# Four chained conditioned layers on one core: the order of the preamble and of the first groups rearranged on all five engines

## The chip, the cores and the metric

The kernel runs on one core of one Trainium2 chip. The metric is the device time of one execution in microseconds. The kernel before has a median of 356.37 over 3 runs (354.98 to 357.11).

## The reference

x is (128, 64, 512): B = 128 batches of C = 64 channels by T = 512 samples, in float32. Four layers follow each other, each added to its input. Written for one batch b:

```
x = x + W0[s_b]^T x + bias[s_b]                       # 8 subjects, 64x64, bias per channel
x = x + x Wb^T + sc1[e_b] * (x Wt^T A1[e_b]^T B1[e_b]^T) Wp^T    # 4 experts of rank 16, on the 512 side
x = x + W2[c_b]^T x                                   # 200 conditions, 64x64
x = x + x W3^T + sc3[a_b] * (x A3[a_b]^T) B3[a_b]^T   # 8 adapters of rank 16
```

The indices s, e, c and a are inputs of shape (128,).

## The kernel before

The layers are linear, so the kernel folds weights first. n13 is the product (I + Wb^T)(I + W3^T), kept as a high and a low part in the fast format (fp32r), as every operand of the steady loop is: a part named _hi is a rounding copy by ScalarE, a part named _lo is VectorE's subtraction of it from the value. The ranks of layers 2 and 4 are folded into u_table (one entry for each of the 32 pairs of an expert and an adapter) and into r_table in DRAM. The two channel layers (W0 and W2) act on the other side and are folded into one 64x64 matrix for each batch, l_hl.

The 128 batches are 64 pairs (t), two batches on the 128 partitions, and 16 groups (h) of GP = 4 pairs (j). For one pair TensorE makes z_product (L376, x against the pair's u_sb, two copies out of u_table), twelve products of x_hl with n13 (L424, called G(t) here), two products R(t) of z_hi and z_lo with the gathered rows r_sb (L428, L429), and then l_product of the pair before (L383). channel_products (L365) make the l matrices of the next group out of w0_b and w2_b.

Each engine has its own order written out by hand, with semaphores between them. `every_group` writes groups 0 and 1 and the last two out and loops over the others.

The preamble: SyncE fetches the weights and four x. TensorE makes q, the P and U products and n13 (four times four products, `n13_product`, L346) from n3_sb and wbase_sb, to which VectorE adds the identity (L653, L661). VectorE builds u_f (L688); ScalarE writes the high parts of u_table (L540) and of P (spread_p, L529), VectorE the low parts of U (L746), a run of four. P (A1 through Wt) and N1A (A3 through I + Wb) lie in pg_f, in words of u_table that are free until it is filled. GpSimd gathers one row of W2 for each batch (w2_rows), and r_table's rows for pair j (gather_r, L862).

The bias goes through layers 2 to 4 as a rank-one term: `s` times `beta`. s is the column sum, for each batch, of the weights that act on the sample side, made by TensorE in bank[7] (column_sums, L404), with two picked parts, pick_e and pick_a, that VectorE selects by adapter (L752 to L768). ScalarE copies it out (L578), SyncE stores it in DRAM and fetches it back broadcast (fetch_s). beta is bias times (I + W2), made by GpSimd in CHUNKS = 8 chunks, a multiplication and an addition each (multiply_add, L843), then folded and turned by TensorE (L442). evacuate_out (L734) adds s times beta to the result.

Two of the waits, as the steps name them:

```
def channel_products(h, parity, part):
    need(pe, w0_ready, 2 * GP * h + GP * (part + 1))
    if part == 0:
        need(pe, w2_b_ready, h + 1)
    need(pe, l_evacuated, 2 * h + part)
```

w2_b comes from w2_low (L700), after w2_high, after the fetch of w2_f, after the store of w2_batch that waits for w2_plus_i (L682).

Of the kernel before, what the change touches and what calls it, by code (L numbers as in the profile page):

```python
# [61 lines left out]
def build(nc, xt, subjects, small, adapters, bias, w0t, w2, wbase, w3t, wt, wpt, a1t, bwt, a3t, bmt, out):  # L62
# [5 lines left out]
    with ctx:  # L68
# [20 lines left out]
        qat_sb = sb("qat_sb", [E1 * RK, E3 * RK])  # L89
        p_hl = sb("p_hl", [128, 2, KT, E1 * RK], f32r)  # L90
# [77 lines left out]
        pg_f = in_u_table(6144, KT, RANKS)  # L168
# [56 lines left out]
        def _(sp):  # L225
# [46 lines left out]
            sp.wait_ge(w2_stored, 16)  # L272
            sp.wait_ge(sum_ready, 1)
            sp.dma_start(sum_batch, sum_f).then_inc(sum_stored, 16)
            sp.wait_ge(sum_stored, 16)
# [6 lines left out]
            def group(h, parity):  # L282
                for j in range(GP):
                    t = GP * h + j
                    if j < 2 and before_end(h, 1) or before_end(h, 2):
                        need(sp, x_ready, t + 3)
                        fetch_x(t + 6, (j + 2) % GP)
                    need(sp, out_copied, t - GP + 1)
                    fetch_s(t, j)
                    if j == 0 and before_end(h, 2):  # L290
                        need(sp, w2_b_ready, h + 1)
                        fetch_w2(h + 2, parity)
                    if not isinstance(h, int) or t >= 2:
                        store(t - 2, (j + 2) % GP)
# [8 lines left out]
        def _(pe):  # L303
# [58 lines left out]
            pe.wait_ge(pg_f_ready, 2)  # L362
            accumulate(bank[4][:, 0:RANKS], lambda k: ones[:, :], lambda k: pg_f[:, k, :]).then_inc(v_done, 1)

# [28 lines left out]
            for m in range(1, KT):  # L393
                n13_product(m)
            pe.wait_ge(pick_e_ready, 1)
            nc.tensor.matmul(bank[5][:, 0:B], qat_sb[:, :], pick_e[0:64, :], start=True, stop=True).then_inc(picked_done, 1)
            pe.wait_ge(n13_ready, 1)
            z_product(0, 0, 0)
            pe.wait_ge(u_f_ready, KT)
            channel_products(0, 0, 0)  # L400
            channel_products(0, 0, 1)
            pe.wait_ge(n13_ready, KT)
# [11 lines left out]
            def group(h, parity):  # L414
                for j in range(GP):
# [6 lines left out]
                    for k in range(KT):  # L422
                        for xp, np_ in ((0, 0), (0, 1), (1, 0)):
                            nc.tensor.matmul(g_ps[even][:, :], x_hl[j][:, k, xp, :], n13[:, k, np_, :],  # L424
                                             start=(k == 0 and xp == 0 and np_ == 0), stop=False)
                    need(pe, r_loaded[parity * GP + j], 16 * group_use(h, parity))
# [22 lines left out]
        def _(act):  # L449
# [62 lines left out]
            first_subjects = [load_subjects(0, j) for j in range(GP)]  # L512
            act.wait_ge(combo_ready, 1)
# [10 lines left out]
            for j in range(GP):  # L524
                pair_w0(first_subjects[j], 0, j)
# [10 lines left out]
            act.wait_ge(v_done, 1)  # L536
            act.wait_ge(p_ready, 1)
# [4 lines left out]
            spread_p(0)  # L542
            spread_p(1)
            w2_high(0, 0)
            act.wait_ge(u_table_ready, 3 * KT)
            gather_u(first_combos[0], 0, 0)
            n13_high(1)
            x_high(1, 1, 1)
            n13_high(2)
            gather_u(first_combos[1], 1, 1)  # L550
            x_high(2, 2, 1)
            n13_high(3)
            z_swap(0, 0)
            l_high(0, 0)
            w2_high(1, 1)
            for j in range(GP):
                pair_w0(load_subjects(1, j), 1, j)

            def group(h, parity):
                for j in range(GP):  # L560
# [5 lines left out]
                    if j < GP - 1 or before_end(h, 1):  # L566
                        z_swap(t + 1, 1 - even)
                    if j < 1 or before_end(h, 1):
# [19 lines left out]
        def _(dve):  # L588
# [48 lines left out]
            for hl in range(2):  # L637
                for b in range(2):
                    rows = slice(64 * hl + RB * b, 64 * hl + RB * b + RB)
                    nc.vector.tensor_scalar(r_of_a[rows, :], a_by_pair[rows, :, b], r_row[rows, 1:2], r_row[rows, 0:1],  # L640
                                            ALU.mult, ALU.add).then_inc(r_row_ready, 1)
            dve.wait_ge(r_row_ready, 11)
# [7 lines left out]
            dve.wait_ge(loaded["w3t"], 16)  # L650
            for k in range(KT):
                diag = slice(128 * k, 128 * k + 128)
                nc.vector.tensor_tensor(n3_sb[:, k, diag], n3_sb[:, k, diag], ident[:, :], ALU.add).then_inc(n3_ready, 1)  # L653
# [28 lines left out]
            nc.vector.tensor_scalar(w2_rows[:, 0:C * C:C + 1], w2_rows[:, 0:C * C:C + 1], 1.0, None, ALU.add).then_inc(w2_plus_i, 1)  # L682
            dve.wait_ge(pg_done, 2)
# [8 lines left out]
            dve.wait_ge(p_hi_ready, 1)  # L692
            dve.wait_ge(pg_f_ready, 2)
            minus_hi(p_hl[:, 1, :, :], pg_f[:, :, 0:E1 * RK], p_hl[:, 0, :, :]).then_inc(p_ready, 1)
# [47 lines left out]
            x_low(0, 0)  # L742
            for m in range(KT):
# [3 lines left out]
            dve.wait_ge(w0_table_ready, 1)  # L747
            nc.vector.memset(l_sb[:, :, :], 0.0).then_inc(zeroed, 1)
# [3 lines left out]
            dve.wait_ge(v_done, 1)  # L752
            nc.vector.tensor_tensor(v_pick[0:64, 0:64], bank[4][0:64, 0:E1 * RK], ident[0:64, 0:64], ALU.mult).then_inc(v_ready, 1)
            dve.wait_ge(v_ready, 1)
            nc.vector.reduce_sum(v1_col[0:64, :], v_pick[0:64, 0:64], axis=AXIS_X).then_inc(v_ready, 1)
            dve.wait_ge(v_ready, 2)
            nc.vector.tensor_scalar(pick_e[0:64, :], adapters_sb[0:64, 0, :], place_f[0:64, 1:2], v1_col[0:64, 0:1],
                                    ALU.is_equal, ALU.mult).then_inc(pick_e_ready, 1)
            nc.vector.tensor_tensor(v_pick[:, :], bank[4][:, E1 * RK:RANKS], ident[:, :], ALU.mult).then_inc(v_ready, 1)
            dve.wait_ge(v_ready, 3)  # L760
            nc.vector.reduce_sum(v3_col[:, :], v_pick[:, :], axis=AXIS_X).then_inc(v_ready, 1)
            n13_low(2)
            x_low(2, 2)
            n13_low(3)
            dve.wait_ge(v_ready, 4)
            dve.wait_ge(own_a_ready, 1)
            dve.wait_ge(picked_done, 1)
            nc.vector.scalar_tensor_tensor(pick_a[:, :], bank[5][:, 0:B], v3_col[:, 0:1], own_a[:, :], ALU.add, ALU.mult  # L768
                                           ).then_inc(pick_a_ready, 1)
            z_sum(0, 0)  # L770
            dve.wait_ge(zeroed, 1)
            evacuate_l(0, 0)
            evacuate_l(0, 1)
            l_low(0, 0)
            w2_low(1, 1)
# [9 lines left out]
            def group(h, parity):  # L785
                for j in range(GP):
                    t = GP * h + j
                    even = j % 2
                    if isinstance(h, int) and t == 2:
                        turn_beta()  # L790
                    if not isinstance(h, int) or t >= 2:
# [4 lines left out]
                    if j < GP - 1 or before_end(h, 1):  # L796
                        z_sum(t + 1, 1 - even)
                    if j < 1 or before_end(h, 1):
                        x_low(t + 3, (j + 3) % GP)
                    if j in (1, 2) and before_end(h, 1):  # L800
                        evacuate_l(h + 1, j - 1)
                    if j == 3 and before_end(h, 1):
# [10 lines left out]
        def _(pool):  # L813
# [54 lines left out]
            for j in range(GP):  # L868
                list_r(j, j)
            pool.wait_ge(r_at_ready, GP)  # L870
# [3 lines left out]
            pool.wait_ge(bias_gathered, 16)  # L874
            pool.wait_ge(w2_plus_i, 1)
            for chunk in range(6):
                multiply_add(chunk)
            pool.wait_ge(beta_step, 11)
# [8 lines left out]
            z_mask(0, 0)  # L887

            def group(h, parity):
                for j in range(GP):  # L890
# [11 lines left out]
                    if isinstance(h, int) and t == 0:  # L902
                        for chunk in range(6, CHUNKS):
                            multiply_add(chunk)
# [41 lines left out]
```

## Time and profile before

| what | us |
|---|---|
| median of 3 runs | 356.37 (354.98 to 357.11) |
| profiled execution, its time | 358.09 |
| profiled execution, its span | 355.8 |
| mean granted clock of TensorE | 0.989 |
| issue of fetch_x(6) and fetch_x(7) on SyncE, behind the sum's store | 0.34 and 0.62 |
| fetches of w2_f for groups 0 and 1: first issue; ScalarE's w2_high of group 0 starts | 32.64; 40.98 |
| subtraction of P's high part (256 elements) on VectorE | 0.41 |
| ScalarE's wait for w0 up to 23.52 | 18.4 |

PE is TensorE, PEld its weight loads, DVE VectorE, ACT ScalarE, POOL GpSimd, SP SyncE. Times within the execution count from the start of the span. The span is shorter than the time of the execution by what lies around it.

### The profile page before, as it was taken

How to read it: one execution, taken by the hardware profiler on the slowest of the kernel's cores; microseconds unless marked ns; L12 is line 12 of the kernel's file. 1: busy time of each engine (PE TensorE's matmuls, PEld its weight loads, DVE VectorE, ACT ScalarE, POOL GpSimd, SP SyncE). 2: the span in 40 equal slices, each digit the busy share in tenths (PEclk: the TensorE clock that was granted, in tenths of full speed). 3: DMA queues.
4: the chain of work that ended last, by engine and by line, in shares of the span. 5: the costliest groups of instructions: out<-in, count | busy, mean ns of one | idle time of the engine just before them, and what ended most of it. 6: DMA issues, size and time to landing. Idle time of an engine off the chain costs nothing.

```text
span 355.8 us, 7609 instructions
## 1 busy us (share of the span) xinstructions
PE 341.8 (96%) x1588; PEld 273.0 (77%) x1588; DVE 246.8 (69%) x493; ACT 227.1 (64%) x632; POOL 190.4 (54%) x288
## 2 busy tenths in 40 slices
PE   7899957989999999999999999999999999999994
PEld 7835444868888888888888888888888888888883
DVE  2566982477778677777777777777777777777643
ACT  1023934667868677777777777777777777776640
POOL 1204994846555656565556565656565555555420
PEclk9999987999999999999999999999999999999999
DMA  7997761499888878897888888988888888876532
GB/s 196 412 362 179 140 236 28 133 284 287 246 252 250 242 239 261 241 251 246 231 266 215 274 216 268 234 252 235 251 257 240 255 240 256 241 228 207 178 119 89
DMA packets 53378, 82.16 MB, mean 231 GB/s; under 512 B 22497, under 2 KB 22882, under 8 KB 52722
## 3 DMA queue, kind: packets, MB, share of 16 engines
q1 hardware_dynamic: 47760, 62.68, 59.8%
q0 software_dynamic: 5296, 18.91, 18.0%
q10 hardware_dynamic: 306, 0.39, 0.4%
q8 instruction: 6, 0.10, 0.1%
q14 instruction: 10, 0.08, 0.1%
HBM read 62.03 MB, written 19.92 MB: 230 GB/s over the span
## 4 chain that ended last, share of the span: by engine, by line
PE 85%; DVE 7%; DMA 4%; issue 2%; SPq 1%; ACTq 1%; ACT 1%
PE bank L424 47%; PE bank L389 12%; PE bank L306 10%; PE bank L428 4%; PE bank L429 4%; PE bank L371 2%; DVE u_table L590 2%; DMA s_sb<-sum_batch 2%; PE bank L321 2%; DMA u_table<-wpt 1%; PE bank L340 1%; PE bank L360 1%; PE bank L409 1%; ACTq L456 1%; DVE x_hl L590 1%
## 5 line engine op out<-in xcount | busy, mean ns | idle before, releaser
L424 PE MATMUL bank<-n,x_hl 128*128 128x512 f32 x768 | 190.9, 398 | 0.0
L424 PEld LDWEIGHTS bank<-n,x_hl 128*128 128x128 f32 x768 | 141.3, 190 | 29.2
L883 POOL TENSOR_TENSOR zs<-zw 128x128 f32<-128x128 f32 x64 | 45.8, 716 | 111.5 <-DVE zw L728 111.4
L738 DVE SCALAR_TENSOR_TENSOR out_sb<-s_sb,beta_cols,bank 128x512 f32<-128x512 f32 x64 | 47.8, 747 | 64.3 <-issue 46.5
L863 POOL DMA_INDIRECT r_sb<-r_table,r_at x64 | 65.8, 1028 | 22.8 <-DMA r_table<-out_sb 12.9
L389 PE MATMUL bank<-g_hl,l_hl 128*128 128x512 f32 x192 | 54.5, 392 | 0.8 <-DVE g_hl L590 0.8
L472 ACT CAST w_b<-w_table 128x64 fp32r x128 | 24.8, 243 | 43.3 <-issue 43.3
L590 DVE TENSOR_TENSOR x_hl<-x_f,x_hl 128x512 fp32r<-128x512 f32 x64 | 49.3, 770 | 2.6 <-ACT x_hl L489 1.1
L590 DVE TENSOR_TENSOR g_hl<-bank,g_hl 128x512 fp32r<-128x512 f32 x64 | 43.7, 684 | 7.7 <-ACT g_hl L502 7.7
L502 ACT CAST g_hl<-bank 128x512 fp32r<-128x512 f32 x64 | 37.3, 583 | 15.9 <-PE bank L429 15.7
L466 ACT CAST u_sb<-u_table 128x256 fp32r x128 | 45.5, 403 | 0.7 <-DVE u_table L590 0.4
L885 POOL TENSOR_TENSOR zm<-zs,own_half 128x128 f32<-128x128 f32 x64 | 40.7, 635 | 5.0
L389 PEld LDWEIGHTS bank<-g_hl,l_hl 128*128 128x128 f32 x192 | 36.0, 188 | 9.6 <-issue 1.2
L306 PE MATMUL bank<-x_hl,u_sb 128*128 128x256 f32 x256 | 41.0, 282 | 0.0
L489 ACT CAST x_hl<-x_f 128x512 fp32r<-128x512 f32 x64 | 39.7, 621 | 1.5
L306 PEld LDWEIGHTS bank<-x_hl,u_sb 128*128 128x128 f32 x256 | 37.2, 189 | 2.8
L493 ACT COPY zx<-bank 64x256 f32<-64x256 f32 x64 | 23.7, 370 | 19.9 <-PE bank L306 18.6
L428 PE MATMUL bank<-r_sb,z_hi 128*128 128x512 f32 x64 | 25.4, 398 | 3.0 <-DVE z_lo L590 3.0
L711 DVE TENSOR_REDUCE l_sb<-bank 64x128 f32<-64x256 f32 x64 | 26.8, 418 | 1.1 <-PE bank L371 0.7
L728 DVE TENSOR_TENSOR zw<-bank,zx 128x256 f32<-128x256 f32 x64 | 26.7, 417 | 0.5 <-ACT zx L494 0.5
L429 PE MATMUL bank<-r_sb,z_lo 128*128 128x512 f32 x64 | 25.3, 395 | 0.0
L494 ACT COPY zx<-bank 64x256 f32<-64x256 f32 x64 | 23.4, 365 | 0.7
(110 smaller groups left out, 296.5 us busy)
## 6 DMA issues: line engine op xcount, KB each, us to landing
x_f<-xt SPq DMA_DIRECT2D x64, 256.0 KB, 3.5
s_sb<-sum_batch SPq DMA_DIRECT2D x128, 128.0 KB, 3.4
out<-out_sb SPq DMA_DIRECT2D x64, 256.0 KB, 4.4
w_f<-w_batch SPq DMA_DIRECT2D x32, 128.0 KB
w_batch<-w_rows SPq DMA_DIRECT2D x1, 1792.0 KB, 7.5
u_table<-wpt SPq DMA_DIRECT2D x2, 512.0 KB, 6.1
wbase_sb<-wbase SPq DMA_DIRECT2D x1, 1024.0 KB, 9.2
n_sb<-w3t SPq DMA_DIRECT2D x1, 1024.0 KB, 11.4
```

Source lines behind the costliest of these rows:

```text
L306: last = nc.tensor.matmul(dst, lhs(k), rhs(k), start=(k == 0), stop=(k == KT - 1), **flags)
L389: last = nc.tensor.matmul(out_ps[even][:, :], l_hl[parity][:, lp, j, :], g_hl[even][:, gp, :], start=(lp == 0 and gp == 0), stop=(lp == 1))
L424: nc.tensor.matmul(g_ps[even][:, :], x_hl[j][:, k, xp, :], n13[:, k, np_, :], start=(k == 0 and xp == 0 and np_ == 0), stop=False)
L428: nc.tensor.matmul(g_ps[even][:, :], z_hi[even][:, :], r_sb[parity * GP + j], start=False, stop=False)
L429: nc.tensor.matmul(g_ps[even][:, :], z_lo[even][:, :], r_sb[parity * GP + j], start=False, stop=True).then_inc(g_done, 1)
L466: nc.scalar.copy(u_sb[even][:, :, :, b, :], u_table[:, bass.ds(combos[b], 1), :, :, :].rearrange("p o k h r -> p (o k) h r")).then_inc(u_r ...
L489: nc.scalar.copy(x_hl[j][:, :, 0, :], x_f[j][:, :, :]).then_inc(x_hi_ready, 1)
L590: return nc.vector.tensor_tensor(out_lo, value, hi.bitcast(f32), ALU.subtract)
L738: nc.vector.scalar_tensor_tensor(out_sb[slot], s_sb[slot][:, :], beta_cols[:, bass.ds(t, 1)], out_ps[even][:, :], ALU.mult, ALU.add).then_ ...
L863: nc.gpsimd.indirect_dma_start(r_sb[parity * GP + j].bitcast(f32), None, r_table, bass.IndirectOffsetOnAxis(ap=r_at[j][:, 0:1], axis=0)).t ...
L883: nc.gpsimd.tensor_tensor(zs[even][:, :], zw[even][:, 0:128], zw[even][:, 128:256], ALU.add).then_inc(zs_ready, 1)
L885: nc.gpsimd.tensor_tensor(zm[even][:, :], zs[even][:, :], own_half[:, :], ALU.mult).then_inc(zm_ready, 1)
```

## The change

No arithmetic is added or removed. Operations are put at other places in the order of their engines: the bias chunks on GpSimd, the picks, the ones product and the picked coupling, the copies of w0_b for group 1 with the loads of their indices, the fetches of x(6) and x(7), the additions to n3_sb, the P subtraction, the clearing of l_sb, the evacuations of l, and the first evacuation of out. pg_f gets a buffer of its own.

```diff
+        pg_f = sb("pg_f", [128, KT, RANKS])
-        pg_f = in_u_table(6144, KT, RANKS)

# sync
             sp.dma_start(w2_batch[FIRST:B, :], w2_rows[FIRST:B, :]).then_inc(w2_stored, 16)
-            sp.wait_ge(w2_stored, 16)
+            for t in range(GP + 2, 2 * GP):
+                sp.wait_ge(x_ready, t - GP + 1)
+                fetch_x(t, t - GP)
             sp.wait_ge(sum_ready, 1)
             sp.dma_start(sum_batch, sum_f).then_inc(sum_stored, 16)
+            sp.wait_ge(w2_stored, 16)
             sp.wait_ge(sum_stored, 16)
...
-                    if j < 2 and before_end(h, 1) or before_end(h, 2):
+                    if (j < 2 and before_end(h, 1) or before_end(h, 2)) and (not isinstance(h, int) or t >= 2):

# tensor
-            pe.wait_ge(pg_f_ready, 2)
-            accumulate(bank[4][:, 0:RANKS], lambda k: ones[:, :], lambda k: pg_f[:, k, :]).then_inc(v_done, 1)
...
-            for m in range(1, KT):
-                n13_product(m)
-            pe.wait_ge(pick_e_ready, 1)
-            nc.tensor.matmul(bank[5][:, 0:B], qat_sb[:, :], pick_e[0:64, :], start=True, stop=True).then_inc(picked_done, 1)
+            n13_product(1)
+            n13_product(2)
+            pe.wait_ge(u_f_ready, KT)
+            channel_products(0, 0, 0)
+            n13_product(3)
             pe.wait_ge(n13_ready, 1)
             z_product(0, 0, 0)
-            pe.wait_ge(u_f_ready, KT)
-            channel_products(0, 0, 0)
+            pe.wait_ge(pg_f_ready, 2)
+            accumulate(bank[4][:, 0:RANKS], lambda k: ones[:, :], lambda k: pg_f[:, k, :]).then_inc(v_done, 1)
             channel_products(0, 0, 1)
-            pe.wait_ge(n13_ready, KT)
+
+            def picked_coupling():
+                pe.wait_ge(pick_e_ready, 1)
+                nc.tensor.matmul(bank[5][:, 0:B], qat_sb[:, :], pick_e[0:64, :], start=True, stop=True).then_inc(picked_done, 1)
...
                     for k in range(KT):
+                        if isinstance(h, int) and t == 0:
+                            pe.wait_ge(n13_ready, k + 1)
...
+                    if isinstance(h, int) and t == 0:
+                        picked_coupling()
                     need(pe, r_loaded[parity * GP + j], 16 * group_use(h, parity))

# scalar
             first_subjects = [load_subjects(0, j) for j in range(GP)]
+            second_subjects = [load_subjects(1, j) for j in range(GP)]
...
             act.wait_ge(w0_table_ready, 1)
-            for j in range(GP):
-                pair_w0(first_subjects[j], 0, j)
             act.wait_ge(pg_f_ready, 2)
...
-            act.wait_ge(v_done, 1)
-            act.wait_ge(p_ready, 1)
+            act.wait_ge(p_hi_ready, 1)
+            spread_p(0)
             for m in range(KT):
...
-            spread_p(0)
+            act.wait_ge(p_ready, 1)
             spread_p(1)
             w2_high(0, 0)
+            for j in range(GP):
+                pair_w0(first_subjects[j], 0, j)
             act.wait_ge(u_table_ready, 3 * KT)
             gather_u(first_combos[0], 0, 0)
             n13_high(1)
             x_high(1, 1, 1)
+            gather_u(first_combos[1], 1, 1)
             n13_high(2)
-            gather_u(first_combos[1], 1, 1)
             x_high(2, 2, 1)
+            for j in range(GP):
+                pair_w0(second_subjects[j], 1, j)
             n13_high(3)
             z_swap(0, 0)
-            l_high(0, 0)
             w2_high(1, 1)
-            for j in range(GP):
-                pair_w0(load_subjects(1, j), 1, j)
...
                         z_swap(t + 1, 1 - even)
+                    if isinstance(h, int) and t == 0:
+                        l_high(0, 0)

# vector
+            dve.wait_ge(loaded["w3t"], 16)
+            for k in range(KT):
+                diag = slice(128 * k, 128 * k + 128)
+                nc.vector.tensor_tensor(n3_sb[:, k, diag], n3_sb[:, k, diag], ident[:, :], ALU.add).then_inc(n3_ready, 1)
             dve.wait_ge(r_row_ready, 11)
             for hl in range(2):
...
             nc.vector.tensor_scalar(own_a[:, :], adapters_sb[:, 1, :], place_f[:, 0:1], None, ALU.is_equal).then_inc(own_a_ready, 1)
 
-            dve.wait_ge(loaded["w3t"], 16)
-            for k in range(KT):
-                diag = slice(128 * k, 128 * k + 128)
-                nc.vector.tensor_tensor(n3_sb[:, k, diag], n3_sb[:, k, diag], ident[:, :], ALU.add).then_inc(n3_ready, 1)
...
+            dve.wait_ge(w0_table_ready, 1)
+            nc.vector.memset(l_sb[:, :, :], 0.0).then_inc(zeroed, 1)
             dve.wait_ge(pg_done, 2)
...
                 ).then_inc(u_f_ready, 1)
-            dve.wait_ge(p_hi_ready, 1)
-            dve.wait_ge(pg_f_ready, 2)
-            minus_hi(p_hl[:, 1, :, :], pg_f[:, :, 0:E1 * RK], p_hl[:, 0, :, :]).then_inc(p_ready, 1)
+                if m == 0:
+                    dve.wait_ge(p_hi_ready, 1)
+                    dve.wait_ge(pg_f_ready, 2)
+                    minus_hi(p_hl[:, 1, :, :], pg_f[:, :, 0:E1 * RK], p_hl[:, 0, :, :]).then_inc(p_ready, 1)
...
             n13_low(0)
-            x_low(0, 0)
             for m in range(KT):
...
-            dve.wait_ge(w0_table_ready, 1)
-            nc.vector.memset(l_sb[:, :, :], 0.0).then_inc(zeroed, 1)
+            x_low(0, 0)
             w2_low(0, 0)
             n13_low(1)
             x_low(1, 1)
...
             n13_low(2)
+            dve.wait_ge(zeroed, 1)
+            evacuate_l(0, 0)
             x_low(2, 2)
             n13_low(3)
...
             z_sum(0, 0)
-            dve.wait_ge(zeroed, 1)
-            evacuate_l(0, 0)
-            evacuate_l(0, 1)
-            l_low(0, 0)
-            w2_low(1, 1)
+
+            def pick_e_rows():
+                dve.wait_ge(v_done, 1)
+                nc.vector.tensor_tensor(v_pick[0:64, 0:64], bank[4][0:64, 0:E1 * RK], ident[0:64, 0:64], ALU.mult).then_inc(v_ready, 1)
+                dve.wait_ge(v_ready, 1)
+                nc.vector.reduce_sum(v1_col[0:64, :], v_pick[0:64, 0:64], axis=AXIS_X).then_inc(v_ready, 1)
+                dve.wait_ge(v_ready, 2)
+                nc.vector.tensor_scalar(pick_e[0:64, :], adapters_sb[0:64, 0, :], place_f[0:64, 1:2], v1_col[0:64, 0:1],
+                                        ALU.is_equal, ALU.mult).then_inc(pick_e_ready, 1)
+                nc.vector.tensor_tensor(v_pick[:, :], bank[4][:, E1 * RK:RANKS], ident[:, :], ALU.mult).then_inc(v_ready, 1)
+
+            def pick_a_rows():
+                dve.wait_ge(v_ready, 3)
+                nc.vector.reduce_sum(v3_col[:, :], v_pick[:, :], axis=AXIS_X).then_inc(v_ready, 1)
+                dve.wait_ge(v_ready, 4)
+                dve.wait_ge(own_a_ready, 1)
+                dve.wait_ge(picked_done, 1)
+                nc.vector.scalar_tensor_tensor(pick_a[:, :], bank[5][:, 0:B], v3_col[:, 0:1], own_a[:, :], ALU.add, ALU.mult
+                                               ).then_inc(pick_a_ready, 1)
+
+            pick_e_rows()
...
-                    if isinstance(h, int) and t == 2:
-                        turn_beta()
-                    if not isinstance(h, int) or t >= 2:
+                    if not isinstance(h, int) or t >= 3:
                         evacuate_out(t - 2, even, (j + 2) % GP, h if j < 2 else h + 1)
...
+                    if isinstance(h, int) and t == 0:
+                        pick_a_rows()
+                        evacuate_l(0, 1)
+                        l_low(0, 0)
+                        w2_low(1, 1)
                     if j < 1 or before_end(h, 1):
                         x_low(t + 3, (j + 3) % GP)
                     if j in (1, 2) and before_end(h, 1):
                         evacuate_l(h + 1, j - 1)
+                    if isinstance(h, int) and t == 2:
+                        turn_beta()
+                        evacuate_out(0, 0, 0, 1)

# gpsimd
+            pool.wait_ge(bias_gathered, 16)
+            pool.wait_ge(w2_plus_i, 1)
+            for chunk in range(2):
+                multiply_add(chunk)
             pool.wait_ge(r_at_ready, GP)
             pool.wait_ge(table_stored, 16 * TABLE_PARTS)
             for j in range(GP):
                 gather_r(0, j)
-            pool.wait_ge(bias_gathered, 16)
-            pool.wait_ge(w2_plus_i, 1)
-            for chunk in range(6):
-                multiply_add(chunk)
-            pool.wait_ge(beta_step, 11)
+                multiply_add(2 + j)
...
             z_mask(0, 0)
+            multiply_add(6)
...
-                        for chunk in range(6, CHUNKS):
-                            multiply_add(chunk)
+                        multiply_add(7)
                         fold_beta()
```

## Rows read from the trace of the kernel before

**Rows 1.** The page, part 1: busy time, share of the span, instructions.

```profile
PE 341.8 (96%) x1588; PEld 273.0 (77%) x1588; DVE 246.8 (69%) x493; ACT 227.1 (64%) x632; POOL 190.4 (54%) x288
```

**Rows 2.** Stretches, TensorE: stretch, us, busy (instructions), granted clock, DMA share, GB/s.

```profile
44.99:46.22 1.23, 0.00 (x1) 1.00 0.47 42
47.61:49.98 2.37, 0.00 (x0) 1.00 1.01 408
50.77:55.27 4.50, 4.50 (x14) 0.62 0.17 69
55.27:57.17 1.90, 0.01 (x2) 1.00 0.00 0
57.87:61.21 3.34, 3.34 (x10) 0.50 0.02 5
```

**Rows 3.** Waits between 12 and 85 us: total, times, longest.

```profile
PE bank L428 <- DVE z_lo L590: 3.0, 3, 1.9
...
PE bank L371 <- DVE l_sb L711: 2.4, 1, 2.4
...
PE bank L396 <- DVE pick_e L757: 1.2, 1, 1.2
...
PE bank L340 <- DVE n_sb L653: 0.6, 1, 0.6
```

**Rows 4.** Timeline of TensorE: start, us, engine, line, operation, count.

```profile
33.13 1.57 PE L306 MATMUL bank<-u_table,ones 128*128 128x192 f32 x8
...
34.53 10.46 PE L306 MATMUL bank<-n_sb,wbase_sb 128*128 128x512 f32 x24
...
62.23 1.12 PE L412 MATMUL bank<-out_sb,pick_a 128*128 128x512 f32 x2
...
63.91 2.96 PE L424 MATMUL bank<-n,x_hl 128*128 128x512 f32 x12
```

**Rows 5.** Timeline of VectorE and GpSimd, from 27 to 63 us.

```profile
27.83 0.23 DVE L682 TENSOR_SCALAR w_rows<-w_rows 128x64 f32<-128x64 f32 x1
...
32.15 0.95 POOL L863 DMA_INDIRECT r_sb<-r_table,r_at  x1 [0.30 <-issue]
...
34.77 0.68 DVE L590 TENSOR_TENSOR x_hl<-x_f,x_hl 128x512 fp32r<-128x512 f32 x1
...
35.38 6.45 DVE L590 TENSOR_TENSOR u_table<-s_sb,u_table 128x512 fp32r<-128x512 f32 x4
...
36.77 1.38 POOL L837 TENSOR_TENSOR beta_prod<-w_rows,bias_rows 128x512 f32<-128x512 f32 x1
...
38.23 1.61 POOL L848 TENSOR_TENSOR beta_sum<-beta_sum,beta_prod 128x512 f32<-128x512 f32 x1
...
42.30 1.22 DVE L590 TENSOR_TENSOR w_b<-w_f,w_b 128x512 fp32r<-128x512 f32 x1
...
45.38 0.79 DVE L757 TENSOR_SCALAR pick_e<-adapters_sb,place_f,v_col 64x128 f32<-64x128 int32 x1
...
50.50 0.86 DVE L711 TENSOR_REDUCE l_sb<-bank 64x128 f32<-64x256 f32 x2 [0.66 <-PE bank L371]
...
51.58 0.46 POOL L883 TENSOR_TENSOR zs<-zw 128x128 f32<-128x128 f32 x1
...
61.72 1.27 POOL L848 TENSOR_TENSOR beta_sum<-beta_sum,beta_prod 128x512 f32<-128x512 f32 x1
```

**Rows 6.** Timeline of ScalarE: high parts of U, then P.

```profile
34.73 2.18 ACT L540 CAST u_table<-s_sb 128x512 fp32r<-128x512 f32 x4 [3.96 <-PE bank L306]
...
36.81 4.25 ACT L531 CAST u_table<-p_hl 128x512 fp32r<-128x512 f32 x8
```

**Rows 7.** The chain that ended last, from the sum's copy to out(1).

```profile
63.39 0.60 ACT wbase_sb L578
...
70.19 5.64 DMA s_sb<-sum_batch
...
75.85 0.75 DVE out_sb L738
```

More of the change, by code:

```diff
@@ L751, in _ @@
             x_low(1, 1)
[L752 to L758, printed above, removed]
@@ L759, in _ @@
-            nc.vector.tensor_tensor(v_pick[:, :], bank[4][:, E1 * RK:RANKS], ident[:, :], ALU.mult).then_inc(v_ready, 1)
-            dve.wait_ge(v_ready, 3)
-            nc.vector.reduce_sum(v3_col[:, :], v_pick[:, :], axis=AXIS_X).then_inc(v_ready, 1)
             n13_low(2)
+            dve.wait_ge(zeroed, 1)
+            evacuate_l(0, 0)
             x_low(2, 2)
             n13_low(3)
-            dve.wait_ge(v_ready, 4)
-            dve.wait_ge(own_a_ready, 1)
-            dve.wait_ge(picked_done, 1)
@@ L768, in _ @@
-            nc.vector.scalar_tensor_tensor(pick_a[:, :], bank[5][:, 0:B], v3_col[:, 0:1], own_a[:, :], ALU.add, ALU.mult
-                                           ).then_inc(pick_a_ready, 1)
-            z_sum(0, 0)
-            dve.wait_ge(zeroed, 1)
-            evacuate_l(0, 0)
-            evacuate_l(0, 1)
-            l_low(0, 0)
-            w2_low(1, 1)
+            z_sum(0, 0)
+            def pick_e_rows():
[7 more added lines that the diff above has]
+                nc.vector.tensor_tensor(v_pick[:, :], bank[4][:, E1 * RK:RANKS], ident[:, :], ALU.mult).then_inc(v_ready, 1)
```

## The prediction

> **What bounds the kernel now.** The profiled execution took 358.09 us, of which 355.8 is span; the median of the runs shown is 356.37. I make every sum in the span and subtract the difference from the median. The page's first part comes first: TensorE is busy 96% of the span [rows 1], so from the steady groups on the end is set by TensorE, and a microsecond taken from the preamble comes off the end as long as no other engine or transfer takes over. So the question is what TensorE loses before the steady groups, and the other views are read for that. The table of stretches shows three idle ones, 1.23, 2.37 and 1.90 us, and two in which it is busy at a granted clock of 0.62 and 0.50 [rows 2]. Its waits name what came last: pick_e of VectorE, l_sb (its second channel product), and z_lo three times, 3.0 us with the longest 1.9, the one in rows 2; the other two make 1.1; an early one on n_sb is 0.6 [rows 3].
>
> What that adds up to: idle 1.23 + 2.37 + 1.90 + 1.1 + 0.6 = 7.2. Twelve products of one pair take 2.96 at full clock [rows 4] and 4.50 in the slowed stretch: 1.5. The eight column-sum products took 3.34 and would take 8 x 2.96 / 12 = 1.97: 1.4. Together **10.1 us** is the most that a better order of this stretch can give.
>
> **The change part by part.**
>
> *The identity added to n3_sb ahead of r_rows.* Five small VectorE operations stood between the landing of w3t and the first addition; they go behind it. TensorE's next product waited 0.6 for it [rows 3] and then ran without a gap to 44.99 [rows 4]. All of this arrives some 0.57 earlier. The moved r_rows feed only r_at, which GpSimd used 13 us later.
>
> *Pick and sum products.* The product of ones with pg_f (1.57) leaves its place ahead of n13 and now fills time behind z_product(0) [rows 4]; nothing of it is saved, but n13_product(1) starts 1.4 earlier, at 33.13 - 0.57 = 32.6. Two n13 products are 2 x 10.46 / 3 = 7.0, so TensorE comes to channel_products(0,0,0) at 39.5. The picked coupling goes behind G(0), my name for the twelve n-by-x products of pair 0. Its pick_e (0.79, the longest of its VectorE steps) [rows 5] then lies under G(0): the idle 1.23 goes. So does the idle 2.37: it came because evacuate_l(0,0) stood behind the picks, and it now stands ahead of them.
>
> *The new wait.* channel_products(0,0,0) now stands ahead of n13_product(3), and it wants w2_b_ready. Everything queued behind it on TensorE waits: n13(3), z, G(0). On VectorE w2_low comes behind four u_table subtractions and x_low(0). The u_table run began at 35.38. Ahead of it x_low (spaced 0.6) and the P subtraction with its gap (0.41 and about 0.5) go away, the 0.57 is added, and the P subtraction comes in between the u_f sums, which costs about 0.25: it starts at 34.2. The price of the run is the open one. With GpSimd multiplying all the time the four take 6.45, 1.6 each, and w2_low 1.22; a subtraction of the same size with GpSimd not multiplying takes 0.68 [rows 5]. Free: 34.2 + 5 x 0.62 + 0.95 = 38.3, where 0.62 is my estimate of the spacing of such operations under overlap and 0.95 that of w2_low undisturbed (midway from 0.68 to 1.22), so no wait at all. Contended throughout: 34.2 + 6.45 + 0.95 + 1.22 = 42.8, a wait of 3.3; x_low is taken midway here too. GpSimd now alternates a gather (0.95 + 0.30) with a chunk (1.38 + 1.61), so it multiplies 3.0 of each 4.25 us, 70%. I take 38.3 + 0.70 x 4.5 = 41.4, a wait of **1.9**, bounds 0 and 3.3.
>
> VectorE alternates with GpSimd there: 1.6 is about one operation of each, and GpSimd's add goes from 1.27 alone to 1.61 [rows 5]. The Trainium skill, SBUF — State Buffer, section "SBUF: two separate sides", says that a VectorE operation with two SBUF inputs and a GpSimd operation that reads SBUF hold a shared port by turns, the other blocked; the trace agrees (0.68 alone, 1.6 beside), and the rule speaks against starting the chunks at once when w2_plus_i comes, for the P subtraction then meets them.
>
> That meeting: chunks 0 and 1 run from 27.3 to about 31.1 and the only VectorE operation with two SBUF inputs there is the P subtraction. It costs 0 to 1.3 in front of u_f sums 1 to 3, of which TensorE's n13(2) needs only the second: hidden on TensorE, and within the bounds of the wait above. GpSimd's total: two chunks fewer remain between the table's landing and z_mask(0), 31.0 + 4 x 4.25 = 48.0 instead of 51.5 [rows 5], and z_mask(0) has until TensorE ends G(0), at about 50.5.
>
> *ScalarE.* Its eight P copies (4.25) are split around the four U copies (2.18) [rows 6] and no longer wait for the ones product; w2_high comes at about 37 and pair_w0 by 39, ahead of w2_low, so they do not price the new wait. The first store of w2_batch needs w2_plus_i, which moves with the 0.57; its fetches were issued from 32.6 and ScalarE found them landed at 41.0 (table of the profile before). Loading the register values of group 1 at the start lies in ScalarE's idle time (18.4 us up to 23.5) and costs nothing; in the old place these loads and copies held z_high(0) and with it TensorE for the 1.90. That idle stretch goes, and with the three long gaps the reason for the slowed clock goes too.
>
> *SyncE.* Two x fetches stand ahead of the sum's store instead of between it and the s fetches; their issues cost 0.34 and 0.62 there, and w2_stored is long over by then. After the sum's copy, out(1) waits for s: the transfer takes 5.64. Sum row to out(1) is now 11.9 (63.99 to 75.85) [rows 7]. It should be 1 to 2 less. What is late next is the serial chain behind the picked coupling: pick_a, evacuate_l(0,1) (0.86) [rows 5], l_high, l_low, w2_low(1,1), about 3.7 free and 5 contended, against 4.7 of TensorE work (one R pair, the column sums, two picked sums of 1.1) [rows 4]. I keep 0.6 of waits for this and for s, bounds 0 and 2.
>
> *The rest.* pg_f in its own home removes a hazard; the same copies are made, so its cost is zero beyond what is said. memset of l_sb (0.5) falls in VectorE's idle time before the P products. evacuate_out(0) goes behind x_low and evacuate_l in its pair: nothing reads it sooner.
>
> **Sum.** 10.1 - 1.9 - 0.6 = 7.6. The profiled execution would be 350.5, the median 356.37 - 7.6 = **348.8**.
>
> **The rivals.**
>
> *The clock falls in the new gap.* In rows 2 the clock was low after the gap of 2.37 and again after that of 1.90, and stayed full after 1.23. A gap of 1.9 at the new place could do it again: n13_product(3), 3.5 us, would take up to 1.7 longer. Against it: the work on both sides of this gap is dense. 348.8 + 1.7 = 350.5, up to 352 with the contended 3.3. The Trainium skill, TensorE: Matmul & The Clock Gate, Part 1, says that TensorE's clock is gated down to 1.2 GHz after idling; the trace agrees with its 0.50, and by this rule alone the time is that of this rival.
>
> *The chain behind the picked coupling takes over.* If contention holds l_low and w2_low(1,1), or s(1) lands no sooner relative to the groups, TensorE waits again ahead of channel_products(1) or R(3), where it now waits 0.9: 3 to 4 us more than my 0.6. 352.5.
>
> *Nothing reaches the end.* If the steady groups were paced by transfers, they would give the lead back: 356. Their TensorE share of 96% speaks against it.
>
> *Slower.* w2_low comes very late, because the fetch of w2_f from w2_batch lands late beside the gathers. It decides from the point at which the wait before n13(3) reaches 1.9 + 7.6 = 9.5, w2_b_ready at 49.0; at 52 the time is 359. The fetches were taken at 41.0 without a wait, 8 us before that point.
>
> **How the numbers follow.** Forecast 0.47 (its own range 347.3 to 350), clock 0.27, chain 0.12, nothing 0.06, slower 0.05, better than 345.8 0.03. The low end is the whole 10.1 and half a microsecond of the runs' spread, 345.8; the high end is the chain rival with the same spread, 353.0. Under half a per cent (1.8 us) this kernel can't be told from no change. Faster: 0.47 + 0.27 + 0.12 + 0.03 = 0.89; same 0.06; slower 0.05.
>
> **What the profile after would show.** TensorE's product on n3_sb without its 0.6 wait; n13_product(1) from about 32.6; one gap of some 1.9 ended by w2_b before the first channel product at 41.4; granted clock 1.00 over G(0) and the column sums; the picked coupling behind G(0) with no wait; the sum copied at about 56.5 instead of 63.4; the table's gathers spaced by chunks. Wrong if: the gap is over 3.3, the granted clock falls in n13(3) or G(0), or z_lo or s_sb again hold R(2) or R(3) by more than 1.

## The result and the profile after

The changed kernel has a median of 352.62 us over 4 runs (351.06 to 353.25); the kernel before, with a fourth run beside it, 356.74 (354.98 to 357.39). The ratio is 0.9889, with an interval from 0.9853 to 0.9925: faster by 1.1%, about 4 us. The forecast of 348.8 promised 7.6. The time lies outside the forecast's own range, 347.3 to 350, and only just inside the outer one, 345.8 to 353.0, whose slow end was set by a rival. The direction held and the size did not: about half of the gain was there.

The profiled execution took 353.25, with a span of 351.0 against 355.8. Page, part 1, and the clock row of part 2 (each digit a fortieth of the span; the row before had a 7 in its slowed stretch):

```profile
PE 337.0 (96%) x1588; PEld 269.3 (77%) x1588; DVE 250.7 (71%) x493; ACT 227.3 (65%) x632; POOL 190.0 (54%) x288
...
PEclk9999999999999999999999999999999999999999
```

TensorE's share is unchanged, 96% [rows 1], and the clock row is full throughout. Its waits from 12 to 85 us (total, times, longest), the same view as [rows 3]:

```profile
PE bank L371 <- DVE w_b L600: 3.1, 1, 3.1
PE bank L436 <- DVE z_lo L600: 2.7, 1, 2.7
PE bank L371 <- issue: 0.8, 1, 0.8
```

The waits for pick_e, l_sb and n_sb are gone. Two new ones stand there: 3.1 for w2_b ahead of the first channel product, and 0.8 ahead of channel_products(1). For that one the view names no releaser; VectorE's w2_low(1,1) ended at 56.87 and the product started at 56.97, so I take it as the cause. z_lo now costs 2.7 at once, ahead of R(3), and nothing ahead of R(0).

TensorE's timeline shows where each of these is:

```profile
12.75 3.84 PE L309 MATMUL bank<-u_table,wbase_sb 128*128 128x128 f32 x32 [0.24 <-DMA wbase_sb<-wbase]
...
16.43 3.60 PE L343 MATMUL bank<-n_sb,u_table 128*128 128x512 f32 x8
...
31.68 7.13 PE L309 MATMUL bank<-n_sb,wbase_sb 128*128 128x512 f32 x16
...
41.92 0.48 PE L371 MATMUL bank<-w_b 128*128 128x256 f32 x2 [3.10 <-DVE w_b L600]
...
48.17 2.96 PE L430 MATMUL bank<-n,x_hl 128*128 128x512 f32 x12
...
51.47 0.50 PE L436 MATMUL bank<-r_sb,z_hi 128*128 128x512 f32 x1
...
52.05 2.00 PE L413 MATMUL bank<-n,ones_r 128*128 128x512 f32 x8
...
56.97 0.48 PE L371 MATMUL bank<-w_b 128*128 128x256 f32 x2 [0.81 <-issue]
...
72.71 0.47 PE L436 MATMUL bank<-r_sb,z_hi 128*128 128x512 f32 x1 [2.68 <-DVE z_lo L600]
```

The product on n3_sb starts at 16.43, not 17.77. Of these 1.3 us, 0.6 is the wait that the change removed [rows 3]; the other 0.7 is there already ahead of it (the long product on wbase_sb starts at 12.75, not 13.42). It isn't the change's doing: in e4 below, which is the kernel before with one edit on ScalarE, that product starts at 12.87. So of the 4.8 us between the two spans about 0.7 belongs to the executions, and 4.1 is left, close to the 4.1 between the medians. n13(1) and n13(2) start at 31.68, G(0) starts at 48.17, R(0) at 51.47, the column sums take 2.00 instead of 3.34 [rows 2]. R(3) starts at 72.71 against 77.54 before: 4.83 sooner, and this lead reaches the end whole, 4.8 in the span. All of the result is made before 75 us.

VectorE and GpSimd (DVE, POOL) around the first two waits; L857 and L868 are GpSimd's multiplications and additions of the bias, L883 its gathers, L600 every subtraction of a high part:

```profile
29.89 1.35 DVE L600 TENSOR_TENSOR p_hl<-pg_f,p_hl 128x256 fp32r<-128x256 f32 x1
...
33.56 5.72 DVE L600 TENSOR_TENSOR u_table<-s_sb,u_table 128x512 fp32r<-128x512 f32 x4
...
38.88 1.27 POOL L883 DMA_INDIRECT r_sb<-r_table,r_at  x1
...
39.80 1.97 DVE L600 TENSOR_TENSOR w_b<-w_f,w_b 128x512 fp32r<-128x512 f32 x1
...
40.16 1.05 POOL L857 TENSOR_TENSOR beta_prod<-w_rows,bias_rows 128x512 f32<-128x512 f32 x1
...
53.49 1.70 DVE L600 TENSOR_TENSOR l_hl<-l_sb,l_hl 128x512 fp32r<-128x512 f32 x1 [0.69 <-ACT l_hl L515]
...
54.71 1.61 POOL L868 TENSOR_TENSOR beta_sum<-beta_sum,beta_prod 128x512 f32<-128x512 f32 x1
...
55.12 1.75 DVE L600 TENSOR_TENSOR w_b<-w_f,w_b 128x512 fp32r<-128x512 f32 x1
...
56.20 0.59 ACT L588 COPY wbase_sb<-bank 128x512 f32<-128x512 f32 x1 [0.68 <-PE bank L416]
...
56.79 1.22 DVE L600 TENSOR_TENSOR x_hl<-x_f,x_hl 128x512 fp32r<-128x512 f32 x1
```

The P subtraction takes 1.35 instead of 0.4, the u_table run 5.72 [rows 5: 6.45], and w2_low 1.97, longer than in the profile before (1.22). From 53.5 on three subtractions in a row, l_low, w2_low(1,1) and x_low(3), take 1.70, 1.75 and 1.22.

The chain that ended last, from there to out(1) (start, us, what; SPq is SyncE's queue of issues):

```profile
58.03 0.33 SPq L239
...
58.41 3.28 DMA sum_batch<-wbase_sb
...
62.29 1.45 SPq L250
...
65.80 5.19 DMA s_sb<-sum_batch
...
71.01 0.75 DVE out_sb L751
```

ScalarE ends the copy of the sum at 56.79 (the row above it). SyncE issues its store only at 58.41, because it stands behind fetch_x(7), which waits for x_ready 4, the x_low(3) that ends at 58.0. The store then takes 3.28 from issue to landing, one issue of s(0) takes 1.45, and out(1) starts at 71.01. From the end of the sum's copy to out(1) it is 14.2 us; before it was 11.9 [rows 7]. VectorE waited 3.75 of this at out(1), with the z_lo that R(3) needs (72.28) queued behind it:

```profile
71.01 0.75 DVE L751 SCALAR_TENSOR_TENSOR out_sb<-s_sb,beta_cols,bank 128x512 f32<-128x512 f32 x1 [3.75 <-DMA s_sb<-sum_batch]
```

### The profile page after: what moved, and what is told of

Same layout as the page of the kernel before. It is cut to its first block, busy times and chain, and to the rows that moved or that the text cites. A ratio compares the mean times of both kernels' runs of the same rounds, so it can differ in the third digit from the quotient of the medians.

```text
span 351.0 us, 7608 instructions
## 1 busy us (share of the span) xinstructions
PE 337.0 (96%) x1588; PEld 269.3 (77%) x1588; DVE 250.7 (71%) x493; ACT 227.3 (65%) x632; POOL 190.0 (54%) x288
## 4 chain that ended last, share of the span: by engine, by line
PE 85%; DVE 6%; DMA 5%; SPq 2%; issue 1%; ACT 0%; DVEq 0%
PE bank L430 49%; PE bank L309 13%; PE bank L389 12%; PE bank L436 4%; PE bank L437 4%; DMA wbase_sb<-wbase 3%; PE bank L371 2%; DVE u_table L600 2%; DMA s_sb<-sum_batch 1%; DVE w_b L600 1%; PE bank L343 1%; DMA sum_batch<-wbase_sb 1%; SPq L250 1%; DVE s_sb L700 1%; DVE x_hl L600 0%
## 5 line engine op out<-in xcount | busy, mean ns | idle before, releaser
L883 POOL DMA_INDIRECT r_sb<-r_table,r_at x64 | 67.0, 1048 | 9.6 <-issue 3.2
L600 DVE TENSOR_TENSOR x_hl<-x_f,x_hl 128x512 fp32r<-128x512 f32 x64 | 50.5, 789 | 2.6 <-ACT x_hl L497 1.0
L600 DVE TENSOR_TENSOR g_hl<-bank,g_hl 128x512 fp32r<-128x512 f32 x64 | 43.8, 684 | 3.3 <-ACT g_hl L510 3.3
```

Source lines behind the costliest of these rows:

```text
L600: return nc.vector.tensor_tensor(out_lo, value, hi.bitcast(f32), ALU.subtract)
L883: nc.gpsimd.indirect_dma_start(r_sb[parity * GP + j].bitcast(f32), None, r_table, bass.IndirectOffsetOnAxis(ap=r_at[j][:, 0:1], axis=0)).t ...
```

## The experiments

Seven kernels, timed against the kernel before on the same chip. The first four share a median of before of 356.31, the last three one of 355.78, and the change itself stands against 356.74. So two kernels of the table are better compared by their ratios, where 0.001 is 0.36 us; each ratio is uncertain by about 0.003, which is 1 us.

| run | median us | ratio to before, interval | span of its profile |
|---|---|---|---|
| the change | 352.62 | 0.9889 (0.9853 to 0.9925) | 351.0 |
| e1, x(7) behind the sum's store | 351.08 | 0.9871 (0.9842 to 0.9900) | 348.1 |
| e2, bias chunks narrow | 346.74 | 0.9748 (0.9718 to 0.9777) | 345.6 |
| e3, n13(3) first | 348.66 | 0.9799 (0.9771 to 0.9827) | 346.4 |
| e4, before with early loads | 353.97 | 0.9951 (0.9919 to 0.9982) | 350.7 |
| e5, e1 and e3 | 347.81 | 0.9784 (0.9753 to 0.9815) | 345.1 |
| e6, e5 with w2_f behind s(1) | 347.32 | 0.9769 (0.9738 to 0.9800) | 345.2 |
| e7, gathers first | 353.18 | 0.9932 (0.9902 to 0.9962) | 351.1 |

**e1. SyncE's order.**

```diff
-            for t in range(GP + 2, 2 * GP):
-                sp.wait_ge(x_ready, t - GP + 1)
-                fetch_x(t, t - GP)
+            sp.wait_ge(x_ready, 3)
+            fetch_x(6, 2)
             sp.wait_ge(sum_ready, 1)
             sp.dma_start(sum_batch, sum_f).then_inc(sum_stored, 16)
+            sp.wait_ge(x_ready, 4)
+            fetch_x(7, 3)
             sp.wait_ge(w2_stored, 16)
```

> The changed kernel with one edit on SyncE: fetch_x(7) and its wait for x_ready 4 stand behind the store of the sum instead of ahead of it. In the profile after, the sum was copied out at 56.79 and its store issued only at 58.41, and TensorE waited 2.68 us for z_lo behind s_sb. Theory A (the order on SyncE): the store is issued within 0.1 us of the copy, out(1) starts 1.5 to 2.7 us sooner relative to the sum's copy (14.2 us now), the wait ahead of R(3) falls from 2.68 to under 1, and the median falls by 1.7 to 2.7 us. Rival B (the transfers themselves are slow, whatever their order): the store goes out sooner but s(1) lands no more than 0.5 us sooner, and the median moves less than 1 us.

The median fell by 1.5, less than the 1.7 to 2.7 of theory A, and by the ratios only by 0.6, under the 1 us of rival B; the intervals overlap. The times don't tell A from B. The profile is plainer. SyncE's issues and out(1) (L752):

```profile
56.86 0.34 SPq L275 DMA_DIRECT2D sum_batch<-wbase_sb  x1
...
58.09 0.33 SPq L239 DMA_DIRECT2D x_f<-xt  x1
...
58.95 1.13 SPq L250 DMA_DIRECT2D s_sb<-sum_batch  x2
...
67.78 0.75 DVE L752 SCALAR_TENSOR_TENSOR out_sb<-s_sb,beta_cols,bank 128x512 f32<-128x512 f32 x1 [0.47 <-DMA s_sb<-sum_batch]
```

The store goes out at 56.86, straight after the copy, and lands 2.0 later, so that s(0) is fetched at 58.95 and out(1) starts at 67.78: 10.9 us after the copy instead of 14.2. The wait for z_lo ahead of R(3) is gone from TensorE's waits:

```profile
PE bank L372 <- DVE w_b L601: 3.1, 1, 3.1
PE bank L372 <- issue: 0.8, 1, 0.8
PE bank L310 <- DMA wbase_sb<-wbase: 0.2, 1, 0.2
```

The first gap (3.1) is as it was, and the span is 2.9 shorter, the 2.7 of the wait with it. In this trace the order on SyncE is the cause of that wait (theory A). How much of it every execution pays isn't shown: the ratios leave anything from 0 to about 2 us open.

**e2. GpSimd's chunks made narrow.**

```diff
-                rows = C // CHUNKS
-                target = beta_sum[:, :] if chunk == 0 else beta_prod[:, chunk % 2, :]
+                rows = C // CHUNKS if chunk == 0 else 1
+                target = beta_sum[:, :] if chunk == 0 else beta_prod[:, chunk % 2, 0:C]
...
-                    nc.gpsimd.tensor_tensor(beta_sum[:, :], beta_sum[:, :], beta_prod[:, chunk % 2, :], ALU.add)
+                    nc.gpsimd.tensor_tensor(beta_sum[:, 0:C], beta_sum[:, 0:C], beta_prod[:, chunk % 2, 0:C], ALU.add)
```

> The changed kernel with GpSimd's bias chunks 1 to 7 cut to 64 of their 512 elements (the bias part of the result is left out for those), in the same place and number. Theory C (VectorE's subtractions are held by GpSimd's chunks): the run of four u_table subtractions falls from 5.72 us to 2.5 to 3, w2_low(0,0) from 1.97 to about 0.7, TensorE's wait ahead of the first channel product from 3.10 to 0 to 0.5, the wait ahead of channel_products(1) (0.81) goes, and with x_low(3) sooner the s fetches too; the median falls by 3.5 to 6 us. Rival D (the subtractions are slow by the strided target in u_table, and w2_low waits for something else): the four still take over 5 us and the wait stays over 2.5.

VectorE's run and w2_low, and all that TensorE waits for between 12 and 85 us:

```profile
32.95 2.71 DVE L600 TENSOR_TENSOR u_table<-s_sb,u_table 128x512 fp32r<-128x512 f32 x4
...
37.29 0.69 DVE L600 TENSOR_TENSOR w_b<-w_f,w_b 128x512 fp32r<-128x512 f32 x1 [0.93 <-ACT w_b L487]
```

```profile
PE bank L436 <- DVE z_lo L600: 1.5, 1, 1.5
```

The run takes 2.71 instead of 5.72, w2_low 0.69 instead of 1.97, and TensorE waits neither ahead of the first channel product nor ahead of the second group's. The median is 5.9 under that of the change (5.0 by the ratios), in the upper half of theory C. Target and strides are the same, so D is out: the subtractions are slow because of what GpSimd does beside them. What is left is 1.5 ahead of R(3), with SyncE's order unchanged: the sum's store took 2.9 and the transfer of s(1) 6.0 there.

**e3. n13(3) ahead of the channel product.**

```diff
             n13_product(1)
             n13_product(2)
+            n13_product(3)
             pe.wait_ge(u_f_ready, KT)
             channel_products(0, 0, 0)
-            n13_product(3)
```

> The changed kernel with n13_product(3) back ahead of channel_products(0,0,0). Theory E (the 3.10 us ahead of the channel product is a pure matter of order): n13(3) fills the gap, G(0) starts 1.5 to 3 us sooner, and what is late next is z_mask(0) on GpSimd, which ended at 48.8 in the profile after; R(0) then moves from 51.5 to about 50, and the median falls by 1 to 2 us. Rival F (the work behind is bound by VectorE's run, not by TensorE): G(0) starts less than 0.7 us sooner and the median moves less than 0.7.

TensorE's waits, and VectorE's l_low, w2_low(1,1) and x_low(3):

```profile
PE bank L436 <- DVE z_lo L600: 1.7, 2, 1.4
PE bank L371 <- DVE l_sb L724: 0.7, 1, 0.7
PE bank L309 <- DMA wbase_sb<-wbase: 0.3, 1, 0.3
```

```profile
51.61 0.69 DVE L600 TENSOR_TENSOR l_hl<-l_sb,l_hl 128x512 fp32r<-128x512 f32 x1 [0.69 <-ACT l_hl L515]
...
52.22 0.68 DVE L600 TENSOR_TENSOR w_b<-w_f,w_b 128x512 fp32r<-128x512 f32 x1
...
52.82 2.00 DVE L600 TENSOR_TENSOR x_hl<-x_f,x_hl 128x512 fp32r<-128x512 f32 x1
```

The gap of 3.1 is filled; G(0) starts at 45.63, 2.5 sooner, and R(0) at 49.31, 2.2 sooner, now held 0.3 by z_lo. That is theory E, and F is out. But the median fell by 4.0 (3.2 by the ratios) where 1 to 2 was expected. Two losses behind went with it. l_low and w2_low(1,1) now fall beside a gather of GpSimd instead of chunk 7, and take 0.69 and 0.68, so channel_products(1) doesn't wait (0.8). And the wait ahead of R(3) is 1.4 instead of 2.7. 2.2 + 0.8 + 1.3 = 4.3, against 4.6 in the spans.

**e4. One part alone on the kernel before.**

```diff
             first_subjects = [load_subjects(0, j) for j in range(GP)]
+            second_subjects = [load_subjects(1, j) for j in range(GP)]
...
-                pair_w0(load_subjects(1, j), 1, j)
+                pair_w0(second_subjects[j], 1, j)
```

> The kernel before with one part of the change alone: the index loads for the w0_b copies of group 1 stand at ScalarE's start; the copies stay in their old place, ahead of group 0. By my prediction these loads held z_high(0) and with it TensorE for 1.90 us ahead of R(0): that wait shrinks to under 0.5, and the granted clock stays at 1.00 over the column sums (they were at 0.50), so the median falls by 2.5 to 3.5 us. Rival G: GpSimd's or VectorE's work takes the place of the wait, or the clock stays low since G(0) runs at half clock anyway: the median falls by less than 1.9.

TensorE in G(0), R(0) and the column sums, and the granted clock of the stretches:

```profile
50.42 4.05 PE L424 MATMUL bank<-n,x_hl 128*128 128x512 f32 x12
...
54.32 0.39 PE L428 MATMUL bank<-r_sb,z_hi 128*128 128x512 f32 x1
...
54.77 2.01 PE L409 MATMUL bank<-n,ones_r 128*128 128x512 f32 x8
```

```profile
50.00:52.00 2.00, 2.00 (x7) 0.50 0.37 156
52.00:54.00 2.00, 2.00 (x8) 0.80 0.00 0
```

R(0) follows G(0) with no gap, so the 1.90 was indeed the loads' doing, and the column sums run at full clock in 2.01. G(0) itself is still slow: it stands behind the gaps for pick_e and l_sb, which this kernel keeps. The median fell by 2.3 (12 runs, 352.22 to 356.52), under the 2.5 to 3.5 I expected and above the 1.9 of the rival; by the ratio the fall is 1.7 (0.6 to 2.9), on the rival's side of 1.9. So the profile settles the wait, and the times don't settle whether a saving through the clock comes on top. By the ratios this part alone brings 0.5% of the change's 1.1%, about half.

**e5. e1 and e3 together.** The edits are those shown.

> Two edits together on the changed kernel: n13_product(3) ahead of channel_products(0,0,0), and fetch_x(7) behind the store of the sum. With the first alone TensorE still waited 1.38 us ahead of R(3) for s_sb in its profile, and 0.69 and 0.30 elsewhere. If the two losses are independent (theories A and C/E), the wait ahead of R(3) goes and the median is 1.2 to 1.8 us under that of the first edit alone (348.66): 346.9 to 347.5. If they overlap (with G(0) sooner the sum's transfer has time enough), the median stays within 0.6 of 348.66.

All that TensorE waits for:

```profile
PE bank L372 <- DVE l_sb L725: 0.6, 1, 0.6
PE bank L437 <- DVE z_lo L601: 0.3, 1, 0.3
```

The wait ahead of R(3) is gone, and the span is 1.3 under that of e3. The medians differ by 0.85, which lies between the two expectations, and the ratios by 0.0015, 0.5 us, which lies within the second; both are within the intervals. The profile says independent, the times don't decide.

**e6. Another order of the fetches.**

```diff
-                    if j == 0 and before_end(h, 2):
+                    if j == (1 if isinstance(h, int) and h == 0 else 0) and before_end(h, 2):
```

> As the run with both orders, and the fetch of w2_f for group 2 (two transfers, 1.30 us of issue) stands behind the fetch of s(1) instead of ahead of it. If any wait of TensorE for s(1) is left it goes, and the median falls by that wait, at most 0.7; if none is left, or if the later w2_f then holds w2_high(2), the median is the same or up to 1 us more.

347.32 with a span of 345.2: not told apart from e5, in whose profile no wait for s was left, so the second half of the expectation holds. This is the fastest full kernel of the study, 2.3% under before and 1.2% under the change by the ratios (0.9769 against 0.9889).

**e7. The bias chunks back behind the gathers.**

```diff
-            pool.wait_ge(bias_gathered, 16)
-            pool.wait_ge(w2_plus_i, 1)
-            for chunk in range(2):
-                multiply_add(chunk)
             pool.wait_ge(r_at_ready, GP)
             pool.wait_ge(table_stored, 16 * TABLE_PARTS)
             for j in range(GP):
                 gather_r(0, j)
-                multiply_add(2 + j)
+            pool.wait_ge(bias_gathered, 16)
+            pool.wait_ge(w2_plus_i, 1)
+            for chunk in range(6):
+                multiply_add(chunk)
```

> The changed kernel with GpSimd's order of before up to z_mask(0): the four gathers at once when the table has landed, then chunks 0 to 5 without a break. By theory C (each GpSimd chunk operation beside a VectorE subtraction costs it about 1 us) the P subtraction falls from 1.35 to 0.4 and the u_table run from 5.72 to 4 to 5, since GpSimd gathers until about 36, while w2_low still takes 1.6 to 2; TensorE's wait ahead of the first channel product falls from 3.10 to 1.5 to 2.5. But chunk 5 then ends at about 51.5 instead of 47.1, z_mask(0) with it, and R(0) starts at 53 to 54 instead of 51.5, so the median rises by 1 to 2.5 us over 352.62. Rival: z_mask(0) isn't what R(0) waits for, and the median falls with the first gap, by about 1.

VectorE's run and w2_low, GpSimd's second half of z_mask(0), TensorE's waits, and the clock behind R(0):

```profile
32.91 3.74 DVE L600 TENSOR_TENSOR u_table<-s_sb,u_table 128x512 fp32r<-128x512 f32 x4
...
38.02 1.75 DVE L600 TENSOR_TENSOR w_b<-w_f,w_b 128x512 fp32r<-128x512 f32 x1
...
50.60 0.45 POOL L904 TENSOR_TENSOR zm<-zs,own_half 128x128 f32<-128x128 f32 x1
```

```profile
PE bank L436 <- DVE z_lo L600: 4.0, 2, 2.8
PE bank L371 <- DVE w_b L600: 1.2, 1, 1.2
```

```profile
52.00:54.00 2.00, 1.66 (x4) 0.62 0.00 0
54.00:56.00 2.00, 2.00 (x6) 0.52 0.00 0
```

Both sides came in the direction of theory C, the first one stronger than expected. The P subtraction takes 0.45, the run 3.74 (4 to 5 expected), the first gap is 1.2 instead of 3.1 (1.5 to 2.5 expected), and w2_low takes 1.75; z_mask(0) ends at 51.05, 2.2 later than in the change, and R(0) waits 2.8 for it. The clock falls behind that gap. The median is 0.6 above the change, less than the 1 to 2.5 expected (1.5 by the ratios), with 12 runs from 351.66 to 356.02, and the intervals overlap. So the early chunks save 2.8 ahead of R(0) and cost 1.9 at the first gap: on balance R(0) starts 0.9 sooner (51.47 against 52.34). Behind it e7 loses 1.3 more to the slow clock (the column sums take 3.26) and gains 1.5 ahead of R(3), where it waits 1.2. R(3) starts at 72.80 against 72.71, and the times don't tell the two orders apart.

## Why the prediction missed the size

The sum was 10.1 - 1.9 - 0.6 = 7.6. With the waits of the profile it is 10.1 - 3.1 - 3.5 = 3.5; the 4.1 that the trace shows leaves 0.6, spread over TensorE's products around the old gaps, which ran closer together. By its own steps:

**What could be won, 10.1: right.** All the gaps named in [rows 2, 3] went away: pick_e now lies under G(0), evacuate_l(0,0) ahead of the picks, the index loads at ScalarE's start, the n3_sb additions leave no wait, and the slowed clock went with them. Only the loads were tried alone (e4); for the others the reason is read from the trace after. The 0.6 of the additions isn't paid each time: e4, with the old order there, shows a wait of 0.17.

**The new wait, 1.9 with bounds 0 and 3.3: place and cause right, size too small.** It was 3.1. The run cost 5.72, near what 70% contention gives (2.5 + 0.70 x 4 = 5.3); w2_low took 1.97, above my upper bound of 1.22. I took that bound from a w2_low that GpSimd had held by part of one operation; here it stood beside the end of a gather and a whole multiplication. The start of the run was also worked out wrongly: with the terms given it is 35.38 - 0.6 - 0.41 - 0.5 - 0.57 + 0.25 = 33.55 and not 34.2, so that the wait should have been put at about 1.3 and the forecast 0.65 lower. The run did start at 33.56, but by luck: the execution was about 0.7 early, and the P subtraction, which I took to be nearly free, took 1.35 beside the early chunks (with them narrow, in e2, it took 0.47 and the run started at 32.95). TensorE too arrived 0.7 early, at 38.8 and not 39.5, which leaves the wait as it was. e2 shows that without GpSimd's chunks nothing of it is left, e3 that TensorE's order alone removes it. A plain alternative in the same list of work, n13(3) first, was not weighed in the prediction.

**The 0.6 kept for the chain behind the picked coupling and for s: this is the step that failed.** It was 0.8 + 2.7 = 3.5 in the profile, beyond my bound of 2, and z_lo holding R(3) by more than 1 is one of the signs of being wrong that the prediction names. Two errors. For the chain I took 5 us as the contended case against 4.7 of TensorE work; l_low alone went from 0.69 to 1.70 beside chunk 7 (e3 against the change). For s I wrote that the two x fetches ahead of the sum's store remove their issues from behind it, and made the path 1 to 2 us shorter. I counted the issues that were moved, not the waits that moved with them: the second waits for x_ready 4, and x_low(3) is the last of that same contended run on VectorE. It ended 1.2 us after the sum was ready. Its 256 KB then travelled just ahead of the sum's, whose store took 3.3 from issue to landing with x(7) issued 0.4 ahead of it, 2.9 with 0.6 (e2), 2.1 with 1.4 (e7) and 2.0 with x(7) behind it (e1). The path became 2.4 longer where I had it 1 to 2 shorter. The profile of e1 shows this to be the cause of the 2.7; the times of e1 don't show that every execution pays it.

**The clock rival** (0.27) didn't come in the profiled execution: the clock stayed at 1.00 over a gap of 3.1, longer than the 1.90 after which it had fallen. Over its four executions the mean granted clock was 0.994 to 1.000, against 0.986 to 0.994 in those of before beside the first four experiments and 0.987 to 0.998 beside the last three; some executions may pay part of it, which no profile here shows.

**The chain rival** (0.12, 352.5: "channel_products(1) or R(3)") is what happened, at both of its places. That its time came out too is partly luck: it had 3 to 4 more than my 0.6 on the chain, and in the profile the chain took 2.9 more, the first gap 1.2 more, and 0.6 more was won elsewhere. I gave it too little, since I had priced its contention in the first gap and not there.

**The slower rival, and nothing reaching the end:** both out. ScalarE took w2_f at 36.58, after a wait of 0.8, and R(3)'s lead of 4.83 equals the span's 4.8.

The Trainium skill, SBUF — State Buffer, section "SBUF: two separate sides", has a VectorE operation with two SBUF inputs fully blocked while a GpSimd operation that reads SBUF holds the shared pair. The traces agree: a subtraction of the run takes 0.68 in e2, where the chunks are narrow, and 1.4 in the change, and n13_low, whose one input is in PSUM, takes 0.67 to 0.69 in all runs.

## What to carry to other kernels

When a DMA is moved ahead of another on the same issuing engine, move its wait along in the reckoning: ask which engine releases it, what is queued there, and whether that is sooner than what it now stands before. An engine with slack in its busy share can still be the slow one where its neighbour works: read an operation's time beside the other engine and alone before adding up a chain, and do so in every stretch in which the chain runs, not only in the first. And when a wait is put ahead of independent work, try the order with that work first; here one swap, put on top of the rearrangement, was worth nearly as much again.

## What was not expected of the hardware

A VectorE subtraction can lose twice. w2_low began at 39.80 beside the last 0.35 us of a gather, then a multiplication of 1.05 ran, and it ended at 41.77, 0.6 after that; in e3 an x_low took 2.00 in the same place between a gather (1.46 there, 1.27 in the change) and a multiplication. Whether the gather itself holds it, or only its end, no run separates: an x_low wholly beside the same gather took 0.68.

The clock fell after gaps of 2.37 and 1.90 in the kernel before and of 2.83 in e7, while gaps of 3.10 and 2.68 in the change left it at 1.00 in the profiled execution. The length of a gap alone doesn't say whether the clock falls.
